# The copies of the attention result out of PSUM, made by ScalarE in place of VectorE

## What was changed

`take_heads`, the copy of `o_bank` to `o_raw`, leaves VectorE's list and stands in ScalarE's, behind the exponentials of each half (in job 2, for the first half, behind two weight copies as well). What it waits for is the same: the last L520 of the half, and the transposes of the job before.

```diff
# ScalarE
+            def take_heads(j, b):
+                act.wait_ge(o_full, 2 * j + b + 1)
+                if j > 0:
+                    wait_full(act, "TO", j - 1, b)
+                nc.scalar.activation(o_raw[:, b, :], o_bank[:], ACT.Copy).then_inc(o_drained, 1)
...
                 exponentials(j, 0)
                 if j == 2:
                     weights_hi(FIRST_L1, FIRST_L1 + 2)
+                take_heads(j, 0)
                 exponentials(j, 1)
+                take_heads(j, 1)
                 if j == 2:
                     weights_hi(FIRST_L1 + 2, FIRST_L1_MLP)
...
# VectorE
-            def take_heads(j, b):
-                dve.wait_ge(o_full, 2 * j + b + 1)
-                if j > 0:
-                    wait_full(dve, "TO", j - 1, b)
-                nc.vector.tensor_copy(o_raw[:, b, :], o_bank[:]).then_inc(o_drained, 1)
...
                 if fresh:
                     input_norm(j + 2)
-                take_heads(j, 0)
                 if j > 1:
                     finish(j - 2)
                 if fresh:
                     input_norm_apply(j + 2)
                 if j == 0:
                     weights_lo(6, 3 + W_RING)
-                take_heads(j, 1)
                 normalise_heads(j, 0)
```

## What the kernel has to compute

```python
# layer 0                                        # layer 1 (x is the output of layer 0)
q = layer_norm(x) @ q_w + q_b                    q = x @ q_w + q_b
k, v = ctx @ k_w + k_b, ctx @ v_w + v_b          k, v = concat([ctx, x]) @ kv_w + kv_b
p = softmax(mask(q @ k.T / 4))                   p = softmax(mask(q @ k.T / 16))
h = (p @ v) @ cproj_w + cproj_b + x              h = (p @ v) @ out_w + out_b + x
y = gelu(layer_norm(h) @ fc_w + fc_b)            y = gelu(rmsnorm(h) @ w1 + b1)
out = y @ proj_w + proj_b + h                    out = y @ w2 + b2 + x
```

## Baseline

| what | value |
|---|---|
| time, median of 3 runs | 350.59 us (350.38 to 353.27) |
| span of the profiled execution | 348.8 us |
| TensorE, matmuls | 288.7 us busy, 83% of the span |
| VectorE | 236.4 us, 68% |
| ScalarE | 177.3 us, 51% |
| GpSimd | 111.3 us, 32% |
| mean granted TensorE clock | 0.927 of full |
| chain that ended last, by engine | PE 60%, DVE 23%, issue 9%, ACT 3%, DMA 2% |

### One profiled run, no edit

How to read it: one execution, slowest core, us unless ns; L and a number is a source line. 1 busy time by engine, 2 the same in 40 slices (tenths; PEclk the granted TensorE clock), 3 DMA queues, 4 the chain that set the end, 5 groups by cost and what they waited for, 6 DMA issues and landing times.

```text
span 348.8 us, 7002 instructions
## 1 busy us (share of the span) xinstructions
PE 288.7 (83%) x2640; PEld 258.2 (74%) x2640; DVE 236.4 (68%) x441; ACT 177.3 (51%) x339; POOL 111.3 (32%) x135
## 2 busy tenths in 40 slices
PE   0172956596999799999999999939999999999685
PEld 0072834594999599989986998618998699868684
DVE  5798596648657856775893569973589358853732
ACT  3249342416347835753847458624484843484220
POOL 7513030333017703631350434644335042220200
PEclk9996785858899989999999999967999999999999
DMA  5346038302481376149122821323702183010000
GB/s 188 138 151 181 4 92 214 83 8 55 114 225 35 86 159 212 50 114 220 48 47 49 215 60 32 86 69 82 191 2 56 42 224 79 1 33 2 0 33 30
DMA packets 18433, 32.34 MB, mean 93 GB/s; under 512 B 4824, under 2 KB 7520, under 8 KB 18400
## 3 DMA queue, kind: packets, MB, share of 16 engines
q1 hardware_dynamic: 16672, 29.14, 31.8%
q0 software_dynamic: 1728, 2.76, 3.0%
HBM read 10.19 MB, written 1.05 MB: 32 GB/s over the span
## 4 chain that ended last, share of the span: by engine, by line
PE 60%; DVE 23%; issue 9%; ACT 3%; DMA 2%; SPq 1%; POOL 1%; ACTq 0%; DVEq 0%; POOLq 0%
PE bank L396 26%; PE mlp_bank L396 9%; PE o_bank L520 7%; DVE neg_max L936 7%; PE bank L486 6%; PE bank L506 5%; PE bank L433 3%; PE bank L545 3%; DVE x_norm L886 3%; DVE k_lo L922 2%; DVE q_hi L912 2%; DVE hid_hi L1008 2%; DVE w_lo L860 1%; DVE q_lo L915 1%; DVE o_raw L950 1%
## 5 line engine op out<-in xcount | busy, mean ns | idle before, releaser
L936 DVE TENSOR_REDUCE neg_max<-bank 128x2 f32<-128x512 f32 (+1 forms) x96 | 60.5, 683 | 16.3 <-PE bank L486 15.8
L762 ACT ACTIVATE gelu_raw<-bank,vec 128x256 f32<-128x256 f32 x64 | 26.8, 470 | 70.0 <-PE bank L396 70.0
L520 PE MATMUL o_bank<-probs,v_ones 128*32 128x128 f32 x768 | 36.9, 306 | 15.9 <-DVE o_raw L950 14.5
L486 PE MATMUL bank<-k_stack,q_stack 97*128 97x128 f32 (+1 forms) x256 | 39.8, 304 | 8.4 <-DMA k_stack<-mask_bias 7.8
L748 ACT ACTIVATE probs<-bank 128x512 f32<-128x512 f32 x64 | 34.7, 607 | 17.7 <-PE bank L506 17.4
L486 PEld LDWEIGHTS bank<-k_stack,q_stack 97*128 97x128 f32 x256 | 36.0, 213 | 9.4 <-DVE q_stack L1039 8.0
L506 PE MATMUL bank<-q_stack,k_stack 98*128 98x256 f32 x192 | 38.5, 314 | 1.8 <-DVE k_lo L922 1.0
L396 PE MATMUL mlp_bank<-w_hi,hid_hi 128*128 128x256 f32 x128 | 37.6, 294 | 2.3 <-DVE hid_lo L1010 2.3
L396 PE MATMUL bank<-y_hi,w_hi 128*128 128x256 f32 x128 | 38.0, 297 | 1.4 <-DVE y_lo L900 1.4
L520 PEld LDWEIGHTS o_bank<-probs,v_ones 128*32 128x32 f32 x768 | 19.5, 117 | 26.4 <-issue 16.3
L396 PE MATMUL bank<-y_lo,w_hi 128*128 128x256 f32 x128 | 36.5, 286 | 0.0
(11 more groups left out here) (115 smaller groups left out, 745.3 us busy)
## 6 DMA issues: line engine op xcount, KB each, us to landing
q_stack<-q_hi SPq DMA_DIRECT2D x56, 128.0 KB, 3.4
w_raw<-weights SPq DMA_DIRECT2D x24, 256.0 KB, 3.6
k_stack<-k_hi SPq DMA_DIRECT2D x72, 64.0 KB, 2.3
q_stack<-q_lo SPq DMA_DIRECT2D x28, 128.0 KB, 3.5
ctx_raw<-ctxT SPq DMA_DIRECT2D x8, 256.0 KB, 2.7
k_stack<-k_lo SPq DMA_DIRECT2D x32, 64.0 KB
x_sb<-x SPq DMA_DIRECT2D x4, 256.0 KB, 3.0
k_stack<-k_hi POOLq DMA_DIRECT2D x16, 64.0 KB, 3.0
```

The costliest lines, as they stand in the source:

```text
L486: mm = pe.matmul(bank[:, at:at + n * P], q_stack[rows_, p, e, c, cols], k_stack[rows_, slots, p, c, cols], start=True, stop=True)
L520: mm = pe.matmul(o_bank[32 * h:32 * h + 32, quad * P:quad * P + P], v_ones[:, b, s, 4 * quad + h, :], probs[:, slot, h * P:h * P + P], sta ...
L762: nc.scalar.activation(gelu_raw[:, i % 2, f, :], bank[:, f * T:f * T + T], ACT.Gelu_apprx_tanh, bias=col(layer(j), V_FCB, 2 * i + f)).then ...
L936: nc.vector.tensor_reduce(neg_max[:, b, first:first + 2 * heads - 1:2], bank[:].rearrange("p (h n) -> p h n", h=heads), AX.X, ALU.max, neg ...
```

## A guess before measuring

TensorE was taken to set the end, standing still for a copy in the first five jobs. Gains of 7.5 and 5.5 less a 0.6 loss made 12.4 us, so 350.6 - 12.4 = 338.2 us, range 334.5 to 343.5.

## Measured

Change in run time: -5.2%.

The changed kernel took 334.51 us (median of 4 runs, 329.86 to 336.19) against 350.49 us of the kernel before, run beside it (4 runs, 350.19 to 353.27). The ratio is 0.9481, 95% interval 0.9408 to 0.9554: faster by about 16 us between the medians. The ratio compares the fast runs alone, and the run of 336.19 us counts as slow, so it isn't the ratio of the two medians. The profiled execution of the changed kernel took 334.60 us, with a span of 332.6 us. Lines have moved: L503 is the old L520 (values into `o_bank`), L489 the old L506 (shifted scores), L469 the old L486 (scores), L731 the old L748 (exponentials), L906 the old L915 (`q_lo`); the copy was L950 on VectorE (DVE) and is L737 on ScalarE (ACT).

What follows compares the result with a forecast made beforehand.

Steps and rivals of the forecast that it cites:

- the longest standstill: TensorE before the second half's first L520, put in job 4: 5.6 us earlier start plus 2 us of clock, about 7.5 us.
- the first four jobs: Jobs 0 to 3: the other late copies share 8.7 us of waits, about 2.2 each; 5.5 us counted as gain.
- the moment of the copy: VectorE's list: TensorE waits 14.5 us for the copy behind the query split; idle ScalarE could make it in 0.6 to 0.7.
- The first five jobs: Where TensorE, the engine that sets the end, was said to stand still for a copy, 14.5 us in all.
- The clock behind it: TensorE behind the longest standstill: 32 matmuls took 1.94 us against 1.18 before it; 2 us more estimated over the half.
- The stacking DMAs: Jobs 1 to 3: they don't move as much; job 3's last issues end at 166.05, 2.1 us before the scores needing them.
- VectorE's list in job 0: Start of the jobs: VectorE's list still bounds job 0 in part, within the 5.5 us counted for four jobs.
- The cost on ScalarE: Jobs 5 to 7: the copy pushes the next exponentials back by 0.2 us each, a loss of 0.6 us.
- The feared way to 362 us: Rival: DMAs and query split hold job starts; ScalarE's copy delays exponentials and GELU 0.7 us a half, 11 us; slower 0.02.

## Review

### Why the prediction had the cause right and the size too small

The prediction was 338.2 us, 334.5 to 343.5. The median of all runs, 334.51 us, lies on the range's lower edge, and by the ratio, 0.9481 x 350.49 = 332.3 us, the time is below it. The direction and the cause held. The sum came out at 12.4 us where the spans of the two traced executions differ by 16.2: two of its terms, 7.5 us for the longest standstill and 5.5 us for the first four jobs, were too small (8.9 and 8.0 by the job starts of the two traces), and the range left too little room below.

**The main cause, as forecast: the moment of the copy.** VectorE's copy of the attention result out of PSUM stood in its list behind the split of the next job's queries (in the first two jobs behind an input norm, and in the first behind weight splits, too), and TensorE waited 14.5 us in five places for it. ScalarE makes the copy right behind the last matmul, in 0.60 us, and the wait is gone. What makes the difference is the place in the list, not VectorE's load: with VectorE still making every copy and only one moved ahead of the query split, the kernel took 342.98 us against 350.75. With ScalarE making all copies but held to the old moments, it took 358.22 against 350.75, slower than before, though VectorE was rid of 11 us of work; there the late copies also kept exponentials waiting. In the first four jobs alone, held copies set where they keep no exponential waiting gave 348.44 against 350.89 (ratio 0.9949, interval 0.9893 to 1.0004), and copies not held 345.39 (0.9802, 0.9718 to 0.9885). So in these jobs a smaller part of the gain, 1.8 us by the ratio, may be VectorE's relief; that isn't settled.

**The job was miscounted.** The prediction put the 5.81 us standstill into job 4; counted from 0 it is job 5's, the second of layer 1, and job 4 had no late copy. "The first five jobs" should have been jobs 0 to 3 and 5. The sum did not suffer, since it went by the waits, and these are the five that the trace has.

**The large standstill: 7.5 us forecast, 8.9 measured.** The wait was reckoned at 5.6 us and gave 5.7 (from the job's start to the second half's first matmul, 25.66 us before and 19.93 after). The clock behind it was put at 2 us and gave 2.8: up to the transposes that follow, the half took 7.1 us at a granted clock of 0.50 (1.2 GHz) before, and 4.3 at 1.00 (2.4 GHz) after. That this was the clock, and the clock because of the standstill, is shown by a kernel that moved nothing and filled the gap with 44 useless matmuls: the half took 4.3 us, and the kernel 347.86 us in place of 350.75. The low estimate came from comparing only the last 32 matmuls (1.94 and 1.18 us) and guessing the rest. The Trainium skill, in TensorE: Matmul & The Clock Gate, Part 1, says that the gate passes half of the clock pulses after idleness; the 0.50 behind the 5.8 us standstill agrees.

**The step that failed: 5.5 us for jobs 0 to 3, where the job starts show 8.0.** Three things in it were wrong. The remaining 8.7 us of waits were shared out evenly, 2.2 each; they are 3.73, 1.95, 2.44 and 0.56 in jobs 0, 1, 2 and 3, as the brackets of these lines of the kernel before show:

```profile
51.18 1.94 PE L520 MATMUL o_bank<-probs,v_ones 128*32 128x128 f32 x32 [3.73 <-DVE o_raw L950]
...
87.17 1.94 PE L520 MATMUL o_bank<-probs,v_ones 128*32 128x128 f32 x32 [1.95 <-DVE o_raw L950]
...
120.05 1.37 PE L520 MATMUL o_bank<-probs,v_ones 128*32 128x128 f32 x32 [2.44 <-DVE o_raw L950]
...
152.09 1.08 PE L520 MATMUL o_bank<-probs,v_ones 128*32 128x128 f32 x32 [0.56 <-DVE o_raw L950]
```

The stacking DMAs were taken, from job 3, as the limit of jobs 1 to 3; job 3 did gain only 0.27 us, but it had only 0.56 us of wait to lose. And a slower clock was priced for the large standstill alone. Jobs 1 and 2 gained 2.7 and 3.2 us between the two traces, more than their waits, and the clock came up there as well (granted 0.80 before and 0.91 after over job 1; in job 2, 0.64 over the 2.5 us behind its standstill before and 1.00 after). How much of that clock is the change's doing is open, as told below. The DMAs held the next job only once, by 0.91 us, at the end of job 1. The timeline of the changed kernel there shows it (the last line's bracket is the wait):

```profile
93.37 4.11 SPq L288 DMA_DIRECT2D q_stack<-q_hi  x4
...
99.31 2.00 PE L469 MATMUL bank<-k_stack,q_stack 97*128 97x128 f32 x16 [0.91 <-DMA q_stack<-q_hi]
```

That chain of DMAs also began earlier (its first issue at 78.45 in place of 81.56), since it starts from the keys of a job that itself began earlier. A limit read as a time of day in the old trace moves with what starts it.

**VectorE's list in job 0: right.** The prediction had it bound job 0 in part, and the wait of 3.73 us there gave only 1.8. The normalisation behind the copy still comes after the weight splits in VectorE's list, which end at 54.20 in the changed kernel, and TensorE now waits 4.11 us for it.

**The cost on ScalarE: 0.6 us forecast, 0.2 measured.** Jobs 4, 6 and 7, where the copy had never been late, together lost 0.2 us. An exponential waits for the copy, but it is soon caught up: behind the copy of job 5 seven exponentials took 3.72 us, 0.53 each, while TensorE's steps came 0.79 us apart. The feared way to 362 us, in which ScalarE's copies delay exponentials, does exist when the copy is late: the 358.22 us of the kernel with held copies is that case.

**What stays open.** How much of the 8.0 us in jobs 0 to 3 is owed to the change and how much to the single execution isn't settled. Timed by itself, ScalarE's copying in these four jobs gave 5.5 us by the medians (345.39 against 350.89) and 7 by the ratio, interval 4 to 10. Over job 1 the granted clock was 0.80 before, 0.91 after, and 1.00 with ScalarE's copies in the first four jobs alone, where the job took 28.99 us in place of 32.14; the kernel with the filler, which changes nothing in job 1, took 35.89 us there against 34.83. In job 2 the clock need not fall behind the same wait: with ScalarE copying in job 5 alone, job 2 kept its late copy, yet its matmuls behind the 2.44 us ran at the full clock, and the job took 31.60 us in place of 33.13. This is the line of that kernel; the kernel before took 1.37 us for the same 32 matmuls:

```profile
124.50 1.08 PE L520 MATMUL o_bank<-probs,v_ones 128*32 128x128 f32 x32 [2.44 <-DVE o_raw L961]
```

### What to carry to other kernels

When a producer stands still for a small copy, look at what stands ahead of the copy in its engine's list; an engine that is idle at that moment and already waits for the same producer is a better place for it, and the work to be moved is the late instruction, not the busy time. Price a long standstill of TensorE as the wait plus the stretch behind it at half the clock (here 5.7 and 2.8 us), take a short one's clock as uncertain (behind 2.44 us it fell in one execution and not in another, behind 0.56 us it stayed at 1.00), and read each wait by itself in place of an average. If the copy can still be late, don't put it ahead of work that its new engine could do in the meantime: that turned a gain of 16 us into a loss of 7.5.

### What the runs showed of the hardware that was not expected

VectorE's `q_lo` split, 0.75 us as a rule, took up to 9.42 us in job 5, while GpSimd made eight additions and subtractions back to back. These are VectorE's and GpSimd's rows of the kernel before:

```profile
221.56 10.08 DVE L915 SCALAR_TENSOR_TENSOR q_lo<-q_raw,vec,q_hi 128x512 fp32r<-128x512 f32 x2
```

```profile
221.65 1.43 POOL L1143 TENSOR_TENSOR h_res<-x_sb,bias_rows 128x256 f32<-128x256 f32 x2
223.03 7.39 POOL L1165 TENSOR_TENSOR w_lo<-w_raw,w_hi 128x512 fp32r<-128x512 f32 x6
```

The first of the two splits ends at 230.98, only after GpSimd does (230.42). In the kernel in which VectorE made one copy ahead of the query split, the time in which GpSimd was busy fell on `q_hi` instead (5.01 us for two, against 0.86), and `q_lo` took 1.41 us behind it. VectorE's copy from PSUM in that kernel, by contrast, took 0.69 us from 225.50 while GpSimd was at work. So it seems that the late copy was late by another engine's work, two steps away; no run took GpSimd's work away to test it. The Trainium skill, in SBUF — State Buffer, SBUF: two separate sides, says that VectorE and GpSimd share one pair of ports, which one of them locks for a whole instruction; the 9.42 us agree with such a lock, and VectorE did not get in between GpSimd's instructions. The section gives the pair to whichever starts first, and that this trace does not bear out: the split is recorded as starting 0.09 us before GpSimd's first instruction (221.56 and 221.65), and it was the split that waited.
